# Projecting the queries of the last two head groups two groups ahead in an attention and expert kernel

## What was changed

Slot 28 also projects the queries of group 30, into the bank `ps_kv`, which the keys and values no longer need; their products, squares and rotation are made in that slot as well. Slot 29 gets a body of its own: it flips the queries of group 30 first, projects those of group 31, and makes the scores of group 30 between the two halves of the flips of group 29. Slot 30 flips the queries of group 31, makes the values of group 29 and then the scores of group 31, ahead of both flips of group 30. The rotation of group 31 goes from VectorE to GpSimd. The number of matmuls stays what it was.

```diff
 # GpSimd
@@ def slot(g, n):
+                if n == GROUPS - 3:
+                    return third_last(g, s)
...
+                if n == GROUPS - 4:
+                    pool.wait_ge(s_qTps, g + 2)
+                    q_add(g + 2)
...
+            def third_last(g, s):
+                pool.wait_ge(s_exp[1], g + 1)
+                q_scale(g + 1)
+                scale_probs(g)
+                pool.wait_ge(s_qTps, g + 2)
+                q_add(g + 2)
...
 # ScalarE
+                if n == GROUPS - 4:
+                    act.wait_ge(s_qve, g + 2)
+                    q_squares(g + 2, ps_kv)
...
+            def third_last(g, n, s):
+                q_high(g + 1)
+                for h in range(3):
+                    exponential(g, h)
+                att_high(g, n)
+                exponential(g, 3)
+                p_high(g, 0)
...
+                act.wait_ge(s_qve, g + 2)
+                q_squares(g + 2)
+                p_high(g, 1)
+
+            def before_last(g):
+                exponential(g, 0)
+                exponential(g, 1)
+                q_high(g + 1)
+                exponential(g, 2)
+                exponential(g, 3)
+                att_high(g, GROUPS - 2)
+                p_high(g, 0)
+                p_high(g, 1)
...
 # VectorE
+                if n == GROUPS - 4:
+                    dve.wait_ge(s_qrot, g + 2)
+                    q_products(g + 2, p, ps_kv)
...
-            def before_last(g, p):
+            def third_last(g, p, s, b):
                 maxima(g, smax)
-                q_products(g + 1, p)
-                dve.wait_ge(s_qprod, g + 2)
-                rotate(v_, qrot, qcos, qsin).then_inc(s_qrot, 1)
+                q_low(g + 1)
...
+                v_.tensor_tensor(x2[:, :], ps_o[:, 0:D], x_res[:, :], ALU.add).then_inc(s_x2, KV)
+                dve.wait_ge(s_x2, g - s)
+                v_.bn_stats(bn6[:, 1, :], x2[:, :]).then_inc(s_bn2, KV)
                 reciprocals(g, 0)
...
+                att_low(g)
+                reciprocals(g, 1)
+                dve.wait_ge(s_mv2, g - s)
+                v_.tensor_scalar(xn2[:, :], x2[:, :], mv[:, 1, 0:1], None, ALU.subtract).then_inc(s_xn2, KV)
+                dve.wait_ge(s_qrot, g + 2)
+                q_products(g + 2, p)
+
+            def before_last(g, p):
+                maxima(g, last_max)
+                p_low(g - 1, 0)
+                p_low(g - 1, 1)
+                dve.wait_ge(s_exp[0], g + 1)
+                v_.reciprocal(last_rec[:, 0:2], psums[:, 0:2]).then_inc(s_rec[0], 1)
...
                 q_low(g + 1)
+                reciprocals(g, 1)
                 att_low(g, ps_kv)
...
 # TensorE
+            def third_last(g, p, s):
+                scores(g, p, s)
+                q_flip(g + 1)
+                pe.wait_ge(s_vlo, g - s + KV)
+                values(g - 1, p, s - 1)
+                pe.wait_ge(s_out, g - s - KV)
+                queries(g + 2, p, s + 2)
+                p_flip(g, 0)
+                scores(g + 1, p, s + 1)
+                x2_flips(g - s)
+                pe.wait_ge(s_x2, g - s)
+                pe.wait_ge(s_alo, g - KV)
+                output(g - 1, s - 1)
+                p_flip(g, 1)
+
             def before_last(g, p, s):
-                scores(g, p, s)
-                x2_flips(g - s)
-                queries(g + 1, p, s + 1)
-                values(g - 1, p, s - 1, ps_kv)
                 pe.wait_ge(s_x2T, g - s)
                 q_flip(g + 1)
+                pe.wait_ge(s_qsq, g + 1)
+                values(g - 1, p, s - 1, ps_kv)
+                scores(g + 1, p, s + 1)
                 p_flip(g, 0)
                 p_flip(g, 1)
-                scores(g + 1, p, s + 1)
                 pe.wait_ge(s_alo, g - KV)
                 output(g - 1, s - 1)
                 experts_in(g - s)
...
+                if n == GROUPS - 4:
+                    pe.wait_ge(s_vlo, g + KV)
+                    queries(g + 2, p, s + 2, ps_kv)
```

More of the change, by code:

```diff
@@ L539, in slot @@
                     w_lo_pool(wO + 3)
+            def third_last(g, s):
[4 more added lines that the diff above has]
+                q_add(g + 2)
+                pool.wait_ge(s_mv2, g - s)
+                rsqrt(ve[:, 1:2], mv[:, 1, 1:2], rstd[:, 1:2], s_ve2, s_rstd2, ln_eps, 1, g - s, KV)
+                pool.wait_ge(s_rstd2, g - s)
+                g_.tensor_scalar(half_rstd[:, :], rstd[:, 1:2], 0.5, 1.0, ALU.mult, ALU.mult).then_inc(s_half, KV)
             run_slots(pool, slot)
@@ L566, in squares, with q_squares @@
                 ins.then_inc(done, inc)
-            def q_squares(g):
+            def q_squares(g, ps=ps_q):
                 act.wait_ge(s_qprod, g + 1)
-                squares(ps_q, qss, s_qsq, 1)
+                squares(ps, qss, s_qsq, 1)
             def k_squares(u, ps=ps_kv):
@@ L652, in slot @@
                 s, b, p = flags(n)
+                if n == GROUPS - 3:
+                    return third_last(g, n, s)
+                if n == GROUPS - 2:
+                    return before_last(g)
                 if n == GROUPS - 1:
@@ L684, in slot @@
                     k_high(g - s + KV + 2 * (s - 1), 1 - p, s - 2)
-                if 1 <= n < GROUPS and not early_att(n):
+                if 1 <= n < GROUPS - 2 and not early_att(n):
                     att_high(g, n)
@@ L690, in slot @@
                     v_high(g - s + KV, 1 - p, 0)
[L691 to L694, removed]
+                if n + 1 < GROUPS:
                     q_squares(g + 1)
@@ L738, in last_experts_act, with exponential @@
                               scale=half_rstd[:, 0:1]).then_inc(s_lact, KV)
+            def exponential(g, h):
+                if h % 2 == 0:
+                    act.wait_ge(s_bias[h // 2], g + 1)
+                    act.wait_ge(s_pTps[h // 2], g)
+                ins = a_.activation(probs[:, h, :], ps_s[h // 2][:, (h % 2) * KEYS:(h % 2 + 1) * KEYS],
+                                    ACT.Exp, bias=sbias[:, h:h + 1], scale=qscale[:, h:h + 1],
+                                    accum_out=psums[:, h:h + 1])
+                if h % 2:
+                    ins.then_inc(s_exp[h // 2], 1)
+            def third_last(g, n, s):
[5 more added lines that the diff above has]
+                p_high(g, 0)
+                act.wait_ge(s_x2Tps, g - s)
+                copy(x2T[:, :, :].rearrange("p t n -> p (t n)"), ps_tr[:, 0:D]).then_inc(s_x2T, KV)
+                act.wait_ge(s_qve, g + 2)
[10 more added lines that the diff above has]
+                p_high(g, 1)
             def last_group(g):
@@ L801, in products, with q_products @@
                 return v_.tensor_tensor(out[:, :, :, :], src, by, ALU.mult)
-            def q_products(g, p):
+            def q_products(g, p, ps=ps_q):
                 dve.wait_ge(s_qps, g + 1)
-                products(ps_q, q_tab[p][:, :, :, :], qprod).then_inc(s_qprod, 1)
+                products(ps, q_tab[p][:, :, :, :], qprod).then_inc(s_qprod, 1)
             def k_products(g, p, tile, ps=ps_kv):
@@ L882, in slot @@
                 s, b, p = flags(n)
+                if n == GROUPS - 3:
+                    return third_last(g, p, s, b)
                 if n == GROUPS - 2:
@@ L1032, in maxima @@
                                      ALU.mult).then_inc(s_bias[t], 1)
-            def before_last(g, p):
+            def third_last(g, p, s, b):
                 maxima(g, smax)
-                q_products(g + 1, p)
-                dve.wait_ge(s_qprod, g + 2)
-                rotate(v_, qrot, qcos, qsin).then_inc(s_qrot, 1)
+                q_low(g + 1)
+                dve.wait_ge(s_xres, (g - s) * 4)
+                dve.wait_ge(s_wo, g - s)
+                dve.wait_ge(s_out, g - s - KV)
+                v_.tensor_tensor(x2[:, :], ps_o[:, 0:D], x_res[:, :], ALU.add).then_inc(s_x2, KV)
+                dve.wait_ge(s_x2, g - s)
+                v_.bn_stats(bn6[:, 1, :], x2[:, :]).then_inc(s_bn2, KV)
                 reciprocals(g, 0)
-                reciprocals(g, 1)
                 dve.wait_ge(s_rec[0], g + 1)
@@ L1043, in before_last @@
                                  rsums_dve.unsqueeze(2).to_broadcast([P, 2, KEYS]), ALU.mult).then_inc(s_pn_dve, 1)
+                dve.wait_ge(s_bn2, g - s)
+                v_.bn_aggr(mv[:, 1, :], bn6[:, 1, :]).then_inc(s_mv2, KV)
+                att_low(g)
[10 more added lines that the diff above has]
+                v_.reciprocal(last_rec[:, 0:2], psums[:, 0:2]).then_inc(s_rec[0], 1)
+                dve.wait_ge(s_rec[0], g + 1)
+                v_.tensor_tensor(probs[:, 0:2, :], probs[:, 0:2, :],
+                                 last_rec[:, 0:2].unsqueeze(2).to_broadcast([P, 2, KEYS]),
+                                 ALU.mult).then_inc(s_pn_dve, 1)
                 q_low(g + 1)
+                reciprocals(g, 1)
                 att_low(g, ps_kv)
@@ L1191, in x_flip, with queries @@
                 ins.then_inc(s_xTps, KV)
-            def queries(g, p, s):
-                after(pe, s_qsq, g)
```

(7 more changed lines are left out.)

## The program it belongs to

```python
h = _layernorm(x)                                # (8, 128, 256)
q = _rope(_rms_norm(h @ Wq.T, q_norm_w), itok)   # 16 heads of 128
kv_in = concatenate([ctx, h], axis=1)            # 256 rows a batch
k = _rope(_rms_norm(kv_in @ Wk.T, k_norm_w), ...)  # 4 heads
v = kv_in @ Wv.T
probs = softmax(einsum('bhqd,bhkd->bhqk', q, repeat(k, 4)) * SCALE)
x = x + einsum('bhqk,bhkd->bhqd', probs, repeat(v, 4)) @ Wo.T
y = _layernorm(x)
gate = top2(softmax(y @ router_w.T))
x = x + experts(y, down_w, up_w) * gate          # silu between the two
```

## Baseline

| | |
|---|---|
| median of 3 runs | 325.06 us (324.76 to 325.24) |
| profiled execution, its own time | 324.51 us |
| its span in the profile | 322.8 us |
| PE busy | 309.7 us (96%) |
| DVE busy | 283.3 us (88%) |
| ACT busy | 242.1 us (75%) |
| POOL busy | 225.0 us (70%) |
| chain that ended last | PE 79%, DVE 10%, ACT 6%, issue 3% |
| granted clock, 286 to 313 us | 1.00 |
| granted clock, 313 to 323 us | 0.61 |

### One profiled run, no edit

How to read it: one execution, slowest core, us unless ns; L and a number is a source line. 1 busy time by engine, 2 the same in 40 slices (tenths; PEclk the granted TensorE clock), 3 DMA queues, 4 the chain that set the end, 5 groups by cost and what they waited for, 6 DMA issues and landing times.

```text
span 322.8 us, 6629 instructions
## 1 busy us (share of the span) xinstructions
PE 309.7 (96%) x1914; PEld 262.8 (81%) x1914; DVE 283.3 (88%) x624; ACT 242.1 (75%) x877; POOL 225.0 (70%) x349
## 2 busy tenths in 40 slices
PE   7997999999999999999999999999999999888985
PEld 6474878878888888889888888889888888777763
DVE  4989998999989988999889989999889989888773
ACT  3897989768778877677778877677778877667631
POOL 5998979888878779487866779487866776343210
PEclk9999999999999999999999999999999999999995
DMA  7903130100000100001000100001000100001000
GB/s 241 332 4 100 66 111 37 66 19 31 1 0 19 52 0 1 2 17 51 0 1 18 50 0 0 0 16 49 0 0 0 36 0 0 1 4 32 2 0 33
DMA packets 7081, 11.23 MB, mean 35 GB/s; under 512 B 912, under 2 KB 5392, under 8 KB 7056
## 3 DMA queue, kind: packets, MB, share of 16 engines
q1 hardware_dynamic: 6480, 9.62, 8.9%
q0 software_dynamic: 288, 1.05, 1.0%
q10 hardware_dynamic: 288, 0.26, 0.2%
HBM read 9.88 MB, written 1.05 MB: 34 GB/s over the span
## 4 chain that ended last, share of the span: by engine, by line
PE 79%; DVE 10%; ACT 6%; issue 3%; POOL 1%; DVEq 0%; ACTq 0%; POOLq 0%
PE ps_tr L1157 9%; PE ps_pT L1157 7%; PE ps_o L1152 5%; PE ps_s L1152 5%; PE ps_s L1154 4%; PE ps_s L1153 4%; PE ps_o L1153 4%; PE ps_o L1154 4%; PE ps_q L1152 4%; PE ps_q L1154 4%; PE ps_q L1153 4%; PE ps_kv L1154 3%; PE ps_kv L1153 3%; PE ps_pT L1153 3%; PE ps_pT L1154 3%; PE ps_pT L1152 3%
## 5 line engine op out<-in xcount | busy, mean ns | idle before, releaser
L676 ACT ACTIVATE probs<-ps_s,sbias,qscale 128x256 f32<-128x256 f32 x124 | 68.8, 562 | 37.7 <-DVE sbias L905 37.0
L767 DVE TENSOR_TENSOR pT_lo<-ps_pT,pT_hi 128x512 fp32r<-128x512 f32 x64 | 43.6, 682 | 5.9 <-ACT pT_hi L549 5.8
L263 POOL TENSOR_TENSOR qrot<-qprod 128x256 f32<-128x256 f32 x30 | 22.1, 738 | 33.6 <-DVE qprod L801 33.3
L549 ACT ACTIVATE pT_hi<-ps_pT 128x512 fp32r<-128x512 f32 x64 | 38.1, 598 | 6.9 <-PE ps_pT L1157 6.9
L1157 PE MATMUL ps_pT<-ident,probs 128*128 128x128 f32 x256 | 38.3, 273 | 2.9 <-DVE probs L934 2.3
L470 POOL TENSOR_TENSOR probs<-probs,rsums_pool 128x512 f32<-128x512 f32 x31 | 32.9, 1062 | 10.7 <-DVE rsums_pool L1109 10.7
L801 DVE TENSOR_TENSOR qprod<-ps_q,q_tab 128x1024 f32<-128x1024 f32 x32 | 39.1, 1221 | 1.3 <-PE ps_q L1154 0.5
L1152 PE MATMUL ps_s<-kT_lo,qT_hi 128*128 128x256 f32 x128 | 38.8, 303 | 0.3 <-DVE qT_lo L767 0.2
L898 DVE TENSOR_REDUCE ps_o<-ps_s 128x2 f32<-128x512 f32 x60 | 38.7, 687 | 0.5 <-PE ps_s L1154 0.5
L1157 PEld LDWEIGHTS ps_pT<-ident,probs 128*128 128x128 f32 x256 | 30.5, 140 | 10.1 <-DVE probs L934 3.0
L1154 PE MATMUL ps_s<-kT_hi,qT_hi 128*128 128x256 f32 x128 | 36.0, 281 | 0.0
(11 more groups left out here) (232 smaller groups left out, 982.6 us busy)
## 6 DMA issues: line engine op xcount, KB each, us to landing
w_raw<-in_weights SPq DMA_DIRECT2D x9, 512.0 KB, 3.5
x_ln<-in_x SPq DMA_DIRECT2D x8, 128.0 KB, 2.3
w_hi<-in_weights POOLq DMA_DIRECT2D x2, 512.0 KB, 6.2
x_res<-in_x SPq DMA_DIRECT2D x8, 128.0 KB, 2.0
out<-later_tokens SPq DMA_DIRECT2D x8, 128.0 KB, 1.9
ctx_raw<-in_ctxT SPq DMA_DIRECT2D x6, 128.0 KB, 2.1
w_raw<-in_weights SPq DMA_DIRECT2D x2, 256.0 KB, 4.5
ffn_in_w<-in_experts_in SPq DMA_DIRECT2D x1, 136.0 KB, 5.6
```

Of the source, the lines that this page charges most:

```text
L549: return a_.activation(dst, src, ACT.Copy)
L676: ins = a_.activation(probs[:, h, :], ps_s[h // 2][:, (h % 2) * KEYS:(h % 2 + 1) * KEYS], ACT.Exp, bias=sbias[:, h:h + 1], scale=qscale[:, ...
L767: return v_.tensor_tensor(dst, src, hi.bitcast(F32), ALU.subtract)
```

## On the chip

The kernel now needs 0.71% less time.

The changed kernel takes 322.87 us (median of 4 runs, 322.57 to 323.05), against 324.91 us (4 runs, 324.54 to 325.24) for the kernel before; the ratio is 0.9929, with a 95% interval of 0.9916 to 0.9943. The profiled execution took 323.05 us, with a span of 321.3 us.

A forecast was written before the change was run, and what follows sets the result against it. The prediction took TensorE to bound slots 28 to 31: its waits, put at 4.1 us between issues, would fall to 1.6 us, so the path loses 2.5 us, giving 322.6 us, with a range of 321.7 to 324.0 us.

The forecast's parts named there:

- the projection of group 30 would vanish in slot 28: Slot 28 on TensorE: the 6 query matmuls, 1.4 us, go into gaps of 1.1 us and are missing from slot 29.
- VectorE's second set of products fits: Slot 28: VectorE's extra products fit before the low part of the queries is due; no size given.
- counting idle rows alone is too little: Slots 28 to 31: gaps between issues some 0.2 us longer at larger waits, so 3.3 us was put at 4.1 us.
- The new waits: TensorE's waits in the new order, estimated by laying out the durations: four places, 1.6 us together.
- before the first flips of 29: New TensorE wait ahead of the first probability flips of group 29: 0.3 us.
- for the rotation of 31 on GpSimd: New TensorE wait for group 31's rotation, now two GpSimd instructions of 0.73 us each: 0.4 us.
- before the values of 29: New TensorE wait of 0.4 us, as the low part comes behind the maxima of 30.
- before the scores of 31: New TensorE wait of 0.5 us, as the query low part comes behind a probability product.
- The 2.5 us laid out for the changed slots: Slots 28 to 31: TensorE's waits go from 4.1 to 1.6 us, so the path loses 2.5 us.
- The way in which it could have ended slower: Late slot-28 extras delay scores of 29; slot 30's chain waits: 2 us more each, about 326.5 us; slower's chance 0.03.

## Review

### Why the prediction was right on the sum, and what it had wrong

**The main cause.** Waits of TensorE went from slots 28 to 31, by its idle rows from 3.3 to 1.5 us: the projections made ahead filled those of slot 28, and the scores moved up let the other engines begin earlier on what TensorE waits for later. From the scores of group 28 to the end the profile reads 47.0 us before and 44.1 us after, while PE is busy 309.7 us in both; 2.7 of these 2.9 us lie in the changed slots. With both sets of scores put back and only the queries two groups ahead that part is 46.8 us, and the kernel took 325.05 us against 325.19 us, no difference (ratio 0.9989 to 1.0016). With only the scores of 31 back it is 45.6 us, with only those of 30 back 45.3 us, and with the group-30 projection in slot 28 put behind the flips, out of the waits it fills, 45.6 us. So the projections alone give nothing, and the scores moved up, with that one projection outside the waits, give about half. What the rotation of group 31 on GpSimd instead of VectorE adds (the wait for it went from 0.81 to 0.18 us) wasn't measured by itself.

**That the projection of group 30 would vanish in slot 28.** The forecast was that its 1.4 us fit into 1.1 us of waits by the rows, with the gaps between issues a little longer. Right: from start to start the two gaps are 1.04 and 0.33 us, 1.4 us together, and from the scores of 28 to those of 29 it is 8.95 us before and 8.94 us after. Put behind the query flips, it made that stretch 10.35 us. Also right was that VectorE's second set of products fits: the low part of the queries of 29 begins 7.83 us after the scores of 28 before and 7.81 us after.

**That counting idle rows alone is too little.** The forecast raised 3.3 us of idle rows to 4.1 us, because the gaps between issues are longer than the rows. This was needed: the rows give 3.3 us before and 1.5 us after, a difference of 1.8 us, and the changed slots became 2.7 us shorter. Measured from the start of a matmul to the start of the next, less the usual distance of two such starts, the six gaps before are 4.3 us and the four after 2.1 us, 2.2 us less; each is about 0.17 us longer than its row. A seventh gap, of 0.25 us ahead of the probability flips of group 30, had only 0.09 us of idle time in the rows and is gone as well. The last 0.2 us is in many small distances, such as that behind the first matmul after a wait: 0.22 us instead of 0.12 us in the scores. The Trainium skill says, in "TensorE: Matmul & The Clock Gate", section "Step-by-step: what each phase is for", that the drain of one matmul overlaps the fill of the next only in a stream, so that an isolated one costs more. The trace agrees, though with modelled ends: its chain gives the first matmul of the scores 0.39 us behind a wait and 0.12 us in a stream.

**The new waits.** The forecast laid out four. By rows of the profile: before the first flips of 29, 0.41 us (0.3 foreseen); for the rotation of 31 on GpSimd, 0.18 us (0.4); before the values of 29, 0.66 us (0.4); before the scores of 31, 0.21 us (0.5). Between issues they come to 2.1 us where 1.6 us was foreseen. The place of each was right, every size was off by 0.1 to 0.3 us, and the largest has another cause than the one named. The values of 29 were to wait because the low part of the probabilities comes behind the maxima of 30 on VectorE. But these maxima ended at 294.67 us, and VectorE idled 0.64 us before that low part, until 296.25 us: the wait follows from TensorE's own second flips of 29 (to 295.58 us), ScalarE's copy of them (to 296.22 us) and the low part (to 296.94 us), with only the query flips to fill the time. Only where the scores of 30 were put back late did the maxima hold up the values of 29, for 1.8 us.

**The steps that failed.** One is the cause of the largest new wait, as just said. The other is that the forecast took 2.5 us off a median as if nothing else of it could move. From the scores of 28 to the end the traces give 2.9 us, and the medians first measured differ by only 2.0 us. The start of the program isn't fixed. It opens with 28 flips of PE that run at half pace until the clock comes up, and in the traced pair this came at about 4.7 us before and 7.3 us after: flips of 4.61 and 5.89 us, and every later slot 1.3 to 1.4 us later. The change has no part in this as far as the runs show: nothing ahead of slot 28 was changed, and four variants of the changed kernel with the same 28 flips have them at 4.7 to 5.6 us. With 20 flips in both kernels, the medians were 324.61 and 321.76 us, 2.85 us apart. The kernel before ran from 324.39 to 325.71 us over the 39 runs beside the experiments, 1.3 us, as wide as the difference in the flips of the two traces; but with 20 flips, where the first projection began at 6.16 and 5.83 us in the two traces, the kernel before still spread over 1.4 us, so the start isn't all that moves. That the start is what took back 0.9 us between the medians fits these times but isn't shown for the untraced runs.

**The sum.** 322.6 us was forecast with a range of 321.7 to 324.0 us, and 322.87 us was measured. The 2.5 us laid out for the changed slots were 2.7 us, but as a difference of two terms that were both too small: the gaps before were 4.3 us and not 4.1, with 0.4 us more in the seventh gap and the small distances, and the new ones 2.1 us and not 1.6. Another 0.2 us came from the end of the kernel, which the change didn't touch, and what varies outside the changed slots took back 0.9 us between the medians. So the nearness of the forecast to the result is partly luck.

**The way in which it could have ended slower.** The forecast's way to a slower kernel was that the extra products, squares and rotation run late in slot 28 and hold up slot 29. They didn't: GpSimd ended the rotation of 30 at 287.2 us, while the scores of 29 ran until about 287.6 us, and the flips followed without a wait.

### What to carry to other kernels

Work moved ahead into a gap is only worth something if what waited behind it is moved up as well: here the projections alone filled 1.1 us of idle rows and won nothing that the times show, since the scores, which start the chain over VectorE and ScalarE, stayed where they were. Find the operation that starts the next chain and ask what stands in front of it on the busy engine; and count a removed wait of TensorE with about 0.2 us beside its idle row (0.88 us of idle time stood in a gap of 1.04 us here). To judge a change at the end of a kernel, read the part from a fixed event ahead of it to the end in both traces, as the difference of two medians carries with it what varies elsewhere, here the start and the end.

### What the runs showed of the hardware that was not expected

The moment at which TensorE goes from the half to the full pace varies from run to run. With 28 flips ahead of the first projection, started at 1.87 us, the flips end where it puts them, and everything behind follows. The chain or timeline of six traces gives the time that the flips took, and the scores of group 0 start 13.5 us after their end in all:

| trace with 28 flips | flips took | scores of 0 |
|---|---|---|
| before | 4.61 | 19.97 |
| scores of 30 late | 5.30 | 20.65 |
| projection of 30 behind the query flips | 5.60 | 20.96 |
| after | 5.89 | 21.24 |

and the same with both scores late (first projection at 6.45 us, scores of 0 at 20.11 us) and with the scores of 31 late (6.83 us, 20.48 us). The Trainium skill says in "TensorE: Matmul & The Clock Gate", section "What's actually happening", that this moment depends on how the kernel's start falls against a free-running monitor, and gives a variation of 500 ns either way. The traces agree that it varies, but spread it from about 4.7 to 7.3 us, so the measurement is the wider one.

At the other end the clock falls again, and where it falls decides what the last matmuls cost. The windows read a granted clock of 1.00 from 314 to 315 us and 0.64 from 315 to 316 us before, and 0.74 from 314 to 315 us after; the experts' matmuls of the last batch, before and then after:

```profile
315.25 1.19 PE L1340 MATMUL ps_kv<-ffn_in_w,x2T 128*128 128x128 f32 x4
```

```profile
313.99 0.76 PE L1436 MATMUL ps_kv<-ffn_in_w,x2T 128*128 128x128 f32 x4
```

They ran almost wholly behind the fall before and half ahead of it after. This can be part of the 0.2 us at the end: from the first output matmul behind the wait for `aT_lo` (307.44 us before, 306.18 us after) to the end of the span it is 15.3 us before and 15.1 us after. It is no effect of the change, as the kernel before with 20 flips, whose windows read 1.00 up to 317 us, has 15.1 us there too (from 307.68 to 322.8 us).
